# A four-layer adapted FFN on eight cores: where layer 0's transposes, the low parts and layer 2's masking stand in the engines' orders

**Trace summary.** How to read it: one execution, slowest core, us unless ns; L and a number is a source line. 1 busy time by engine, 2 the same in 40 slices (tenths; PEclk the granted TensorE clock), 3 DMA queues, 4 the chain that set the end, 5 groups by cost and what they waited for, 6 DMA issues and landing times.

```text
span 178.7 us, 2420 instructions; the slowest of 8 cores (177.8 to 178.7 us)
## 1 busy us (share of the span) xinstructions
PE 173.1 (97%) x959; PEld 145.7 (82%) x959; DVE 71.7 (40%) x150; ACT 69.3 (39%) x129; POOL 59.9 (34%) x56
## 2 busy tenths in 40 slices
PE   7999999999999998999999999999999999999992
PEld 7844999888899987988997888888888888888881
DVE  0477677983674566776408101111011110111133
ACT  3313753366544522222495225272252722022200
POOL 2000029999330370000099408337082370000000
PEclk9999999999999999999999999999999999999999
DMA  5999986060600006000007340420700000000014
GB/s 160 246 297 351 310 282 213 9 204 31 205 33 2 0 15 224 0 0 0 0 6 220 94 156 0 123 116 0 235 0 0 4 0 0 0 0 0 0 59 176
DMA packets 4106, 16.83 MB, mean 94 GB/s; under 512 B 512, under 2 KB 1280, under 8 KB 2816
## 3 DMA queue, kind: packets, MB, share of 16 engines
q1 hardware_dynamic: 3744, 16.30, 28.4%
q10 hardware_dynamic: 352, 0.40, 0.6%
HBM read 15.64 MB, written 1.05 MB: 93 GB/s over the span
## 4 chain that ended last, share of the span: by engine, by line
PE 93%; DVE 3%; ACT 2%; issue 1%; DVEq 0%; POOL 0%; ACTq 0%; POOLq 0%
PE psum L451 89%; PE psum L569 2%; DVE residual L1036 2%; PE psum L550 2%; ACT rows L891 1%; ACT h L776 1%; ACT windows_hi L825 0%; DVE rows L1200 0%; ACT aggb_spread L797 0%; PE psum L618 0%; DVE conv_with_context L1146 0%; ACT midT_split L895 0%; DVEq L118 0%; DVE conv_with_context L1143 0%; POOL ones L398 0%
## 5 line engine op out<-in xcount | busy, mean ns | idle before, releaser
L416 POOL TENSOR_TENSOR piece_lo<-piece_raw,piece_hi 128x512 fp32r<-128x512 f32 x36 | 48.1, 1365 | 58.8 <-ACT piece_hi L837 48.9
L1195 DVE TENSOR_TENSOR hidden_lo<-scratch,hidden_hi 128x512 fp32r<-128x512 f32 x16 | 12.7, 794 | 67.3 <-ACT hidden_hi L931 67.3
L926 ACT ACTIVATE scratch<-psum,later_pack 128x512 f32<-128x512 f32 x16 | 11.0, 688 | 46.3 <-PE psum L451 46.3
L451 PE MATMUL psum<-hidden_hi,piece_hi 128*128 128x512 f32 x64 | 25.3, 395 | 0.0
L451 PE MATMUL psum<-hidden_lo,piece_hi 128*128 128x512 f32 x64 | 25.2, 394 | 0.0
L451 PE MATMUL psum<-hidden_hi,piece_lo 128*128 128x512 f32 x64 | 25.2, 394 | 0.0
L451 PE MATMUL psum<-turned_hi,piece_hi 128*128 128x512 f32 (+1 forms) x104 | 23.2, 345 | 0.0
L451 PE MATMUL psum<-turned_hi,piece_lo 128*128 128x512 f32 (+1 forms) x104 | 22.8, 342 | 0.0
L451 PE MATMUL psum<-turned_lo,piece_hi 128*128 128x512 f32 (+1 forms) x104 | 22.7, 340 | 0.0
L837 ACT CAST piece_hi<-piece_raw 128x512 fp32r<-128x512 f32 x36 | 19.9, 619 | 2.0 <-DMA piece_raw<-in_pieces 2.0
L451 PEld LDWEIGHTS psum<-turned_hi,piece_lo 128*128 128x128 f32 x104 | 17.1, 189 | 2.4
(11 more groups left out here) (144 smaller groups left out, 237.6 us busy)
## 6 DMA issues: line engine op xcount, KB each, us to landing
piece_raw<-in_pieces SPq DMA_DIRECT2D x9, 1024.0 KB, 5.3
merge_pack<-in_merge SPq DMA_DIRECT2D x2, 512.0 KB, 5.9
rows<-in_xr SPq DMA_DIRECT2D x1, 1024.0 KB, 10.9
piece_raw<-in_w SPq DMA_DIRECT2D x2, 512.0 KB, 12.0
residual<-in_x SPq DMA_DIRECT2D x2, 512.0 KB, 13.6
lora_pack<-in_lora SPq DMA_DIRECT2D x1, 512.0 KB, 17.7
out<-rows SPq DMA_DIRECT2D x2, 256.0 KB, 2.1
bands<-in_bands SPq DMA_DIRECT2D x1, 384.0 KB, 14.7
```

Of the source, the lines that this page charges most:

```text
L416: last = nc.gpsimd.tensor_tensor(part["lo"], raw[:, n % RAW_SLOTS, q], part["hi"].bitcast(F32), ALU.subtract)
L451: return nc.tensor.matmul(dst, lhsT, rhs, start=start, stop=stop)
L926: nc.scalar.activation(hidden[:, f % 2], up_ps(f), ACT.Gelu_apprx_tanh, bias=later[:, LATER["interb"]][:, f:f + 1]).then_inc(gelu, 1)
L1195: nc.vector.tensor_tensor(hid["lo"][:, slot], hidden[:, f % 2], hid["hi"][:, slot].bitcast(F32), ALU.subtract).then_inc(hid_lo, 1)
```

**Starting point.**

| | before |
|---|---|
| median of the runs, us | 180.44 |
| profiled execution, us | 180.45 |
| its span, slowest core, us | 178.7 (cores 177.8 to 178.7) |
| TensorE busy | 173.1 us, 97% |
| VectorE, ScalarE, GpSimd busy | 71.7, 69.3, 59.9 us |
| chain that ended last, TensorE's share | 93% |
| granted TensorE clock | full in all 40 slices, on all cores |

**Task.**

```python
def cond_mix(x, ...):        # layers 0 and 2
    att = softmax(gelu(gelu(c @ W0 + b0) @ W1 + b1) @ W2 + b2)
    agg_w = einsum('bk,koi->boi', att, weight[..., 0])
    return einsum('boi,bih->boh', agg_w, x) + (att @ bias_k)[:, :, None]
def cond_conv(x, ...):       # layers 1 and 3: 9 taps, 4 groups, along h
    return conv(x, weight) + (c @ c_weight.T)[:, :, None] + bias[None, :, None]
x = x + (y @ W.T + bias + sum_e w[e] * (y @ A[e].T) @ Bf[e].T)      # y = cond_mix(x)
x = x + top-2 gated sum of (y @ A[e].T) @ B[e].T * scale             # y = cond_conv(x)
x = x + (y @ weight.T + bias + (chosen ? (y @ A.T) @ Bw.T : 0))      # y = cond_mix(x)
x = x + gelu(y @ inter_w + inter_b) @ output_w + output_b            # y = cond_conv(x)
```

**Change tried.** On TensorE, the transposes of the first half (`do_turn(0)`) move from behind the whole second half of layer 0's product to between its second and third chunk of four. The convolution of quad 0 is then issued whole, and quad 1's first term comes with it before the second half's transposes. On VectorE, the low parts of quads 0 and 1 move from behind the second half's residual to between the second and third of the three additions that sum the chunks of layer 2's weight. In layer 2, the first half's mask goes ahead of the first half's bias additions, and its low part between those of the two halves.

```diff
             for k in range(S):
+                if k == 2:
+                    do_turn(0, x1_done)
                 for n in range(3):
                     do_z0(1, k, n)
-            do_turn(0, x1_done)
             pe.wait_ge(small_split, BANDS)
             pe.wait_ge(filled, 5)
-            do_conv(0, 0, (0, 1))
+            do_conv(0, 0)
+            do_conv(0, 1, (0,))
             pe.wait_ge(ctx_kept, 1)
             do_turn(1, x1_done)
-            do_conv(0, 0, (2,))
-            do_conv(0, 1)
+            do_conv(0, 1, (1, 2))
             do_back(0, 0)
...
-            def sum_w2():
-
-                dve.wait_ge(piece_loaded[W2], 16)
-                link(nc.vector.tensor_tensor(w_sum[:], raw[:, W2, 0], raw[:, W2, 1], ALU.add))
-                link(nc.vector.tensor_tensor(w_sum[:], w_sum[:], raw[:, W2, 2], ALU.add))
-                nc.vector.tensor_tensor(w_sum[:], w_sum[:], raw[:, W2, 3], ALU.add).then_inc(w2_summed, 1)
-
             x1(0)
-            sum_w2()
+            dve.wait_ge(piece_loaded[W2], 16)
+            link(nc.vector.tensor_tensor(w_sum[:], raw[:, W2, 0], raw[:, W2, 1], ALU.add))
+            link(nc.vector.tensor_tensor(w_sum[:], w_sum[:], raw[:, W2, 2], ALU.add))
+            dve.wait_ge(filled, 5)
+            split_win(0, 0)
+            split_win(0, 1)
+            nc.vector.tensor_tensor(w_sum[:], w_sum[:], raw[:, W2, 3], ALU.add).then_inc(w2_summed, 1)
             x1(1)
-            dve.wait_ge(filled, 5)
-            for q in range(T):
-                split_win(0, q)
+            split_win(0, 2)
+            split_win(0, 3)
             add_context(0, 0)
...
             dve.wait_ge(spread_kept, 1)
+            mask_mid(0)
             add_mixed_bias(0)
+            split_mid(0)
             add_mixed_bias(1)
-
-            mask_mid(0)
-            split_mid(0)
             mask_mid(1)
```

**Estimate beforehand.** The prediction took TensorE, 97% busy at the full clock, to bound the kernel. A loss of 0.3 us in layers 0 and 1 and a gain of 0.67 in layer 2 gave about -0.35, or 180.1 us, between 179.4 and 180.7.

**Outcome.** Change in run time: -0.21%.

The kernel after takes 180.12 us against 180.43 us before, a ratio of 0.9979 with a 95% interval of 0.9970 to 0.9987: 0.3 us faster, small but clear of the noise, and near the predicted 180.1 us. Medians are of all runs and the ratios leave out runs in which cores fell behind, so the two need not agree in the last digit. The clock was granted in full in all 40 slices of the page before and of the page after, and TensorE's busy time is 173.1 us in both. TensorE's own work did not become cheaper; its idle time moved and shrank.

The account below looks back on a forecast made before the run.

Parts of the forecast that it names:

- What bounds the kernel: Whole kernel: TensorE is 97% busy at the full clock, so a reordering can only return idle time.
- Layer 2: 0.67 us back in full: Layer 2: with the mask first, ScalarE's copy follows the product at once and TensorE's 0.67 us wait returns in full.
- the bias additions end late: Layer 2, VectorE: the bias additions were claimed to still end near 68.8 us, before TensorE needs them.
- Layers 0 and 1: 0.3 us lost: Layers 0 to 1: second half's transposes start near 37.05 us, back-transposes near 40.25 instead of 39.91, losing 0.3 us.
- The wait in front: Ahead of the first back-transposes: TensorE, free at 39.3 us, waits about 0.9 us for the context addition.
- Nothing behind swallows it: After layer 2 to the end: TensorE has no waits that could swallow the forecast change of about -0.35 us.
- The slower side: Layer 0, VectorE: late third weight sum or residual delays transposes and chain by another 1 us, giving 180.9 us.

**Why the prediction was right, and where its steps were off.**

**What bounds the kernel.** The forecast said that TensorE, busy for 97% at the full clock, bounds it, and that a reordering can only return idle time. TensorE's busy time is 173.1 us before and after, and the time moved from 180.43 to 180.12 us. The main cause of the outcome is layer 2's mask, moved ahead of the bias additions: alone it made the kernel 0.68 us faster (179.74 against 180.42 us). The reordering in layers 0 and 1 gave about half of that back: alone it made the kernel 0.32 us slower (180.74 us). The sum of the two, -0.36 us, is the whole change (-0.31 us) within 0.05 us.

**Layer 2: 0.67 us back in full.** ScalarE's copy of the last product tile stood in its queue behind a split that waited, through the mask, for 3.23 us of bias additions, though the copy needs none of them. TensorE stood idle for 0.67 us for that copy. ScalarE before (start us, duration us, instruction, idle before):
```profile
68.32 0.41 ACT L895 CAST midT_split<-conv_with_context 48x256 fp32r<-48x256 f32 x1 [4.21 <-DVE conv_with_context L1146]
68.63 0.61 ACT L891 COPY rows<-psum 128x560 f32<-128x560 f32 x1
```
With the mask first, the split runs while the product is still going, the copy waits only for TensorE, and TensorE goes through twenty mixing matmuls in one run. ScalarE after (start us, duration us, instruction, idle before):
```profile
66.50 0.41 ACT L896 CAST midT_split<-conv_with_context 48x256 fp32r<-48x256 f32 x1 [2.00 <-DVE conv_with_context L1145]
67.71 0.63 ACT L892 COPY rows<-psum 128x560 f32<-128x560 f32 x1 [0.81 <-PE psum L451]
```
Now the copy's idle time is put down to TensorE, the producer that it really needs. The size, 0.67 us forecast and 0.68 measured with this part alone, is right to what the medians can tell. The rows put both parts some 0.05 to 0.1 us higher. TensorE before, then after:
```profile
67.12 1.50 PE L451 MATMUL psum<-mix,rows 128*128 128x128 f32 x12
...
70.33 0.36 PE L451 MATMUL psum<-midT_split,lora_out_hi 128*128 128x256 f32 x1
```
```profile
67.51 2.71 PE L451 MATMUL psum<-mix,rows 128*128 128x128 f32 x20
69.97 0.36 PE L451 MATMUL psum<-midT_split,lora_out_hi 128*128 128x256 f32 x1
```
From the twelve mixing matmuls to the adapter's first matmul TensorE took 3.21 us before and 2.46 after, so 0.75 us came back, and it reached the twelve 0.39 us late where the forecast lost 0.3 us. The two shortfalls nearly cancel in the forecast's total: that part of its closeness is luck.

**Layer 2: the bias additions end late, which cost nothing.** The forecast had them end near 68.8 us; they ended at 70.17. Some 0.4 us of that is the later start that the loss in layers 0 and 1 hands on (64.60 against 64.22 us). The largest piece is the mask's second operation, the product with the adapters chosen, which took 1.35 us instead of 0.42 in its new place. TensorE's first matmuls that need the additions started at 71.01, so 0.84 us was left. This step was mis-sized by 1.4 us, and the forecast of the total survived because it lay off the critical path.

**Layers 0 and 1: 0.3 us lost.** The forecast priced a trade. Transposing the first half inside the product removes a wait of 0.33 us, but four convolution terms instead of two then stand ahead of the second half's transposes, and these begin a chain of copy, low parts and context addition that the first back-transposes need. Forecast: transposes at 37.05 us, back-transposes near 40.25 instead of 39.91. Measured: 37.06 and 40.26, with the chain as long as before, 3.14 us. That 37.05 came out to 0.01 us has some luck in it: the forecast added 2.9 us to a convolution start of 34.15 us, and the four terms took 2.84 us from 34.22 us; twice the 1.50 us of two terms before would have been 3.0. The wait in front was forecast at 0.9 us and is recorded as 0.74; the rest is the drain of the last matmul, which the trace counts as busy. Moving the third weight sum behind the second half's residual brought that residual 0.70 us forward and changed neither of the two starts nor the time (180.08 us), so it is TensorE's own order, and not VectorE's, that made the transposes late in this kernel. VectorE's order is close behind: it ends that residual at 36.67 us, and in the kernel before the transposes started at 36.22, so TensorE's order put back alone would bring them forward by 0.39 us at most, not by 0.84. That is an estimate from these rows; no run has it. With two terms in front again, and the sum still behind, the wait on the context addition vanished and the kernel took 179.61 us, 0.5 us less than after. Layer 2's part alone took 179.74 us, so even in this order the part in layers 0 and 1 shows no gain clear of the noise. The 0.9 us expected of that run was too much: the residual can't start before its product ends, and 0.31 us of waiting came up ahead of the transposes instead.

**Nothing behind swallows it.** The forecast said that TensorE has no later wait that could absorb a shift. From 84 to 174 us TensorE is busy without a break in both. The back-transposes of layer 3's third quad start at 85.29 us before and 84.93 after, 0.36 us apart, and VectorE's last output additions start at 175.43 before and 175.09 after, 0.34 us apart. The median shows 0.31 us of it.

**The slower side.** The forecast named a late residual that would take the time to 180.9 us. It did not occur: the residual ended at 36.67 us, as computed, and TensorE reached the transposes at 37.06. The margin was 0.39 us, and with the third weight sum behind that residual, and so a margin of 1.10 us (35.97 to 37.07), the time was the same.

**What to carry to other kernels.**

Price a move by both of its ends: what the moved work no longer holds up, and what now starts later because of what stands in front. When a wait's releaser has long had its input ready, look in that engine's own queue for the instruction ahead of it; here a split that nothing needed yet held back a copy that TensorE stood waiting for. And where one chain of engines hangs behind an instruction, put work of the chain's length behind that instruction, not in front of it, but leave enough in front to cover the chain that produces its input.

**What the runs showed of the hardware.**

The same small masking operation on VectorE (48x256, both inputs in SBUF) took 0.42 us at 67.87 us in the kernel before, when GpSimd had nothing to do, and 1.35 us at 65.11 us in the kernel after. VectorE before:
```profile
67.37 0.47 DVE L1143 SCALAR_TENSOR_TENSOR conv_with_context<-aggb_spread,weight_sums,psum 48x256 f32<-48x256 f32 x1
67.87 0.42 DVE L1146 TENSOR_TENSOR conv_with_context<-conv_with_context,adapter_chosen 48x256 f32<-48x256 f32 x1
```
In the kernel after, GpSimd was in the middle of a subtraction that reads SBUF:
```profile
64.89 1.29 POOL L416 TENSOR_TENSOR piece_lo<-piece_raw,piece_hi 128x512 fp32r<-128x512 f32 x1
```
It ends at 66.18 us, and the masking operation at 66.46, 0.28 us later. The operation right before it, with one of its two tensors in PSUM, took 0.47 us in both places (64.60 after, 67.37 before), although GpSimd was busy at 64.60. With layer 2's part alone the masking operation took 1.35 us at 64.80 and ended 0.27 us behind GpSimd's subtractions (66.15 against 65.88 us); with the other part alone, it took 0.42 us at 68.27, GpSimd idle. GpSimd's own instruction took 1.29 us, as its neighbours did (1.28 to 1.30). These runs fit a stall until GpSimd's instruction is over, rather than a shared rate; they don't vary the kind of operand by itself.

The Trainium skill's page "SBUF — State Buffer", section "Who interferes with whom", says that a VectorE instruction with two SBUF inputs contends with a GpSimd instruction that reads SBUF, and that one with at most one SBUF input, outside the 2-port performance modes, does not. The trace agrees, with 1.35 against 0.42 us and 0.47 against 0.47 us.
